# Maxima over segments of a graph attention layer: taken in three pieces inside the steps of the loop, where they had been one block at each part's end

## The edit

The block `maxima(m)` is cut in three (`k` = 0, 2, 4), each at the end of one of VectorE's steps, and TensorE's two crossings (`ends` and `carries`, `k` = 1, 3) stand at the beginning of the steps between. Piece 0 of part m comes at step 19 + 16 m and piece 4 at step 23 + 16 m, the last step before the iteration in `hooks`. TensorE no longer waits for the block's end; it waits only until the carries were read (`carries_read`) before its next transpose into that bank. ScalarE's exponentials stay where they were. The two preparations of the loop, `film` and `breaks`, run one iteration earlier.

```diff
--- before.py
+++ after.py
@@ -239,6 +239,14 @@
 
         LAG = sz.part_iters + 1
         hooks = [m * sz.part_iters + LAG for m in range(PARTS)]
+
+        PART_STEPS = sz.part_iters * UNROLL
+        PIECES_FROM = LAG * UNROLL - 5
+
+        def piece(i, u):
+
+            m, k = divmod(i * UNROLL + u - PIECES_FROM, PART_STEPS)
+            return (m, k) if 0 <= m < PARTS and k < 5 else (None, None)
 
         def layer0_steps(eng, fn, hook=None):
 
@@ -412,6 +420,7 @@
         hop_out = sem("hop_out")
         exp_in = sem("exp_in")
         exp_out = sem("exp_out")
+        carries_read = sem("carries_read")
         w_made = sem("w_made")
         w_free = sem("w_free")
         w_next = sem("w_next")
@@ -1182,14 +1191,21 @@
                     last = nc.tensor.matmul(dst, lhs, rhs, start=True, stop=True)
                 last.then_inc(hop_out, 1)
 
+            def ends(m):
+                pe.wait_ge(s["grp_copied"], (m + 1) * sz.chunk)
+                wait(pe, w["grp_copied"], m * sz.chunk - 1)
+                hop((FMAX[:, sz.span - 1:sz.span], ident[:, :], ENDS[:, 0:P]), (FMAX2[:, 0:1], ident[:, :], ENDS[:, P:2 * P]))
+
             def carries(m):
-                pe.wait_ge(s["grp_copied"], min((m + 1) * sz.chunk + 1, sz.groups))
                 wait(pe, w["grp_copied"], m * sz.chunk)
-                hop((FMAX[:, sz.span - 1:sz.span], ident[:, :], ENDS[:, 0:P]), (FMAX2[:, 0:1], ident[:, :], ENDS[:, P:2 * P]))
                 hop((CLINE(2), small[0:1, 3:4], CARRIES[:, 0:1]), (CLINE(3), small[0:1, 3:4], CARRIES[:, 1:2]))
-                pe.wait_ge(exp_in, m + 1)
 
             def step(i, u, scores, messages):
+                m, k = piece(i, u)
+                if k == 1:
+                    ends(m)
+                if k == 3:
+                    carries(m)
                 q, slot, turn, v = at(i, u, -1)
                 if scores and valid(q):
                     pe.wait_ge(s["st_made"], q + 1)
@@ -1219,6 +1235,8 @@
                         wait(pe, s["grp_copied"], i * 2 - 1 + (u > 0))
                     else:
                         wait(pe, s["grp_copied"], sz.groups)
+                    if i in hooks and u == 0:
+                        pe.wait_ge(carries_read, hooks.index(i) + 1)
                     nc.tensor.transpose(AEP, ATS[:, (v // 4) % 2, :], ident[:, :]).then_inc(w["grp_turned"], 1)
                 q, slot, turn, v = at(i - LAG, u, -3)
                 if messages and valid(q):
@@ -1229,10 +1247,10 @@
                     pe.wait_ge(w["grp_copied"], hooks.index(i) * sz.chunk + 1)
                     pe.wait_ge(s["grp_copied"], min(i * 2, sz.groups))
                     hop((CLINE(5), CLINE(4)[:, 24:24 + HEADS], HOP[:, 0:HEADS]))
-                if isinstance(i, int) and i == LAG - 1 and u == UNROLL - 1:
+                if isinstance(i, int) and i == LAG - 2 and u == UNROLL - 1:
                     for n in range(2):
                         hop(*((BRKC[:, n * PARTS + k:n * PARTS + k + 1], ident[:, :], BREAKS[:, k * P:(k + 1) * P]) for k in range(PARTS)))
-            layer0_steps(pe, step, carries)
+            layer0_steps(pe, step)
             pe_proj(pe, 1)
             pe_degree(pe)
             pe.wait_ge(mixed["settled"], TURNS_ALL)
@@ -1956,43 +1974,48 @@
                         c(v_.tensor_copy(BRK.rearrange("o m k (h t) -> o (m k) h t", h=HEADS)[:, n * PARTS:(n + 1) * PARTS, :, 1:GROUP + 1],
                                          BREAKS.rearrange("o (x t h) -> o x h t", t=GROUP, h=HEADS)))
 
-            def maxima(m):
-
-
-                dve.wait_ge(s["grp_copied"], (m + 1) * sz.chunk)
-                wait(dve, exp_out, m)
+            def maxima(m, k):
+
                 at_m = AT[:, m % 2, :, :].rearrange("p g e -> p (g e)")
                 ahead, behind = flags[:, m, 0:sz.span], flags[:, m, 1:sz.span + 1]
-
-
-                c(v_.tensor_tensor_scan(FMAX, ahead, at_m, 2 * NEG, ALU.add, ALU.max))
-                c(v_.tensor_tensor_scan(FMAX2[:, ::-1], behind[:, ::-1], at_m[:, ::-1], 2 * NEG, ALU.add, ALU.max))
-                hop()
-                c(v_.tensor_copy(TOP.rearrange("o k (h t) -> o k h t", h=HEADS)[:, :, :, 1:GROUP + 1],
-                                 ENDS.rearrange("o (k t h) -> o k h t", k=2, h=HEADS)))
-                c(v_.tensor_copy(lines(top[0])[:, :, 0:1], carry))
-                c(v_.tensor_tensor_scan(run[0], BRK[:, m, 0, :], top[0], 4 * NEG, ALU.add, ALU.max))
-                c(v_.tensor_tensor_scan(run[1][:, ::-1], BRK[:, m, 1, ::-1], top[1][:, ::-1], 4 * NEG, ALU.add, ALU.max))
-                for k in range(2):
-                    c(v_.tensor_copy(CLINE(2 + k).rearrange("o (t h) -> o h t", h=HEADS), lines(run[k])[:, :, 2 * k:2 * k + GROUP]))
-                dve.sem_inc(hop_in, 1)
-                hops[0] += 1
-                if m:
-
-                    c(v_.tensor_tensor(shift.unsqueeze(2), carry, lines(run[1])[:, :, 1:2], ALU.max))
-                    c(v_.tensor_tensor(shift.unsqueeze(2), carry, shift.unsqueeze(2), ALU.subtract))
-                    c(v_.tensor_scalar(CLINE(4)[:, 32:33], flags[0:1, m, 0:1], -1.0, None, ALU.is_ge))
-                    c(v_.tensor_scalar(shift, shift, CLINE(4)[:, 32:33], None, ALU.mult))
-                    dve.sem_inc(scale_in, 1)
-                c(v_.tensor_copy(carry, lines(run[0])[:, :, GROUP:GROUP + 1]))
-                dve.wait_ge(hop_out, hops[0])
-                c(v_.tensor_copy(small[:, 1:3], CARRIES))
-                c(v_.tensor_tensor_scan(FMAX, ahead, at_m, small[:, 1:2], ALU.add, ALU.max))
-
-                fb, bb = FMAX[:, ::-1], behind[:, ::-1]
-                c(v_.tensor_tensor_scan(fb, bb, fb, small[:, 2:3], ALU.add, ALU.max))
-                c(v_.tensor_tensor(FMAX, at_m, FMAX, ALU.subtract))
-                dve.sem_inc(exp_in, 1)
+                if k == 0:
+                    dve.wait_ge(s["grp_copied"], (m + 1) * sz.chunk)
+                    wait(dve, exp_out, m)
+                    c(v_.tensor_tensor_scan(FMAX, ahead, at_m, 2 * NEG, ALU.add, ALU.max))
+                    c(v_.tensor_tensor_scan(FMAX2[:, ::-1], behind[:, ::-1], at_m[:, ::-1], 2 * NEG, ALU.add, ALU.max))
+                    dve.sem_inc(hop_in, 1)
+                    hops[0] += 1
+                if k == 2:
+                    wait(dve, w["grp_copied"], m * sz.chunk)
+                    dve.wait_ge(hop_out, hops[0])
+                    c(v_.tensor_copy(TOP.rearrange("o k (h t) -> o k h t", h=HEADS)[:, :, :, 1:GROUP + 1],
+                                     ENDS.rearrange("o (k t h) -> o k h t", k=2, h=HEADS)))
+                    c(v_.tensor_copy(lines(top[0])[:, :, 0:1], carry))
+                    c(v_.tensor_tensor_scan(run[0], BRK[:, m, 0, :], top[0], 4 * NEG, ALU.add, ALU.max))
+                    c(v_.tensor_tensor_scan(run[1][:, ::-1], BRK[:, m, 1, ::-1], top[1][:, ::-1], 4 * NEG, ALU.add, ALU.max))
+                    for n in range(2):
+                        c(v_.tensor_copy(CLINE(2 + n).rearrange("o (t h) -> o h t", h=HEADS), lines(run[n])[:, :, 2 * n:2 * n + GROUP]))
+                    dve.sem_inc(hop_in, 1)
+                    hops[0] += 1
+                    if m:
+
+                        c(v_.tensor_tensor(shift.unsqueeze(2), carry, lines(run[1])[:, :, 1:2], ALU.max))
+                        c(v_.tensor_tensor(shift.unsqueeze(2), carry, shift.unsqueeze(2), ALU.subtract))
+                        c(v_.tensor_scalar(CLINE(4)[:, 32:33], flags[0:1, m, 0:1], -1.0, None, ALU.is_ge))
+                        c(v_.tensor_scalar(shift, shift, CLINE(4)[:, 32:33], None, ALU.mult))
+                        dve.sem_inc(scale_in, 1)
+                    c(v_.tensor_copy(carry, lines(run[0])[:, :, GROUP:GROUP + 1]))
+                if k == 4:
+                    dve.wait_ge(s["grp_copied"], min((m + 1) * sz.chunk + 1, sz.groups))
+                    dve.wait_ge(hop_out, hops[0])
+                    c(v_.tensor_copy(small[:, 1:3], CARRIES))
+                    dve.sem_inc(carries_read, 1)
+                    c(v_.tensor_tensor_scan(FMAX, ahead, at_m, small[:, 1:2], ALU.add, ALU.max))
+
+                    fb, bb = FMAX[:, ::-1], behind[:, ::-1]
+                    c(v_.tensor_tensor_scan(fb, bb, fb, small[:, 2:3], ALU.add, ALU.max))
+                    c(v_.tensor_tensor(FMAX, at_m, FMAX, ALU.subtract))
+                    dve.sem_inc(exp_in, 1)
 
             def rescale(m):
 
@@ -2120,13 +2143,16 @@
                     dve.wait_ge(ps[1]["rows_added"], hooks.index(i) * sz.chunk * GROUP)
                     rescale(hooks.index(i))
                     dve.sem_inc(rescaled, 1)
-                if isinstance(i, int) and i == 1 and u * PIECE < NS:
+                if isinstance(i, int) and i == 0 and u * PIECE < NS:
                     film(u)
-                if isinstance(i, int) and i == LAG - 1:
+                if isinstance(i, int) and i == LAG - 2:
                     breaks(u)
+                m, k = piece(i, u)
+                if k is not None:
```

(3 more changed lines are left out.)

## What the kernel has to compute

```python
def _L0_gnn_ref(x, ..., ntype, src, dst):
    ...
    kw = jnp.einsum('ehd,hdo->eho', k[src], rel_att)
    a = jnp.einsum('eho,eho->eh', kw, q[dst]) * rel_pri * inv_sqrt_d
    m = jnp.einsum('ehd,hdo->eho', v[src], rel_msg)
    amax = jax.ops.segment_max(a, dst, num_segments=N)
    ae = jnp.exp(a - amax[dst])
    asum = jax.ops.segment_sum(ae, dst, num_segments=N)
    attn = ae / asum[dst]
    h_agg = jax.ops.segment_sum(m * attn[..., None], dst, num_segments=N).reshape(N, H * Dh)
    ...
```

## Where the time went without the edit

| what | value |
|---|---|
| time, median of 3 runs | 6067.45 us (6057.18 to 6073.34) |
| span of the profiled execution, first to last instruction | 6161.0 us |
| mean granted TensorE clock in it | 0.690 |
| TensorE matmul busy | 3191.4 us (52%) |
| VectorE busy | 3117.9 us (51%) |
| ScalarE busy | 1481.9 us (24%) |
| GpSimd busy | 3362.6 us (55%) |
| maxima blocks, first scan of the first and of the last | 343.0 and 1773.7 us |

### Its profile

One profiled execution on the slowest core, in us unless ns is written; L12 is line 12 of the kernel. 1 busy time (PEld: TensorE's weight loads), 2 busy tenths in 40 slices (PEclk: granted clock), 3 DMA queues, 4 the chain that ended last, 5 costly groups with the idle time before them and its releaser, 6 DMA issues. The chain is left out here.

```text
span 6161.0 us, 68348 instructions
## 1 busy us (share of the span) xinstructions
PE 3191.4 (52%) x15785; PEld 2633.2 (43%) x15785; DVE 3117.9 (51%) x8346; ACT 1481.9 (24%) x2846; POOL 3362.6 (55%) x3531
## 2 busy tenths in 40 slices
PE   6434434434454444444445777777777535443333
PEld 4334434333354333333334656566565434433333
DVE  6546555555587555534443555555555435433333
ACT  2212222222212000001112444444444311111112
POOL 2545555555512666666663555555555466666664
PEclk9566676767666555556667888888888755556555
DMA  3555655656641111112224555555555411111111
GB/s 87 140 153 161 169 163 161 172 160 169 165 112 39 44 46 45 46 49 56 56 56 80 134 132 135 134 136 133 134 138 134 86 47 48 48 48 48 49 48 38
DMA packets 533657, 616.10 MB, mean 100 GB/s; under 512 B 95885, under 2 KB 418126, under 8 KB 533264
## 3 DMA queue, kind: packets, MB, share of 16 engines
q0 software_dynamic: 141168, 347.22, 21.5%
q1 hardware_dynamic: 392096, 264.52, 16.7%
HBM read 527.32 MB, written 84.05 MB: 99 GB/s over the span
## 5 line engine op out<-in xcount | busy, mean ns | idle before, releaser
L815 POOL DMA_INDIRECT G<-tab,SRC x2640 | 2522.5, 956 | 2081.6 <-issue 788.3
L1611 DVE TENSOR_TENSOR ACCR<-ACCR,PSA 128x128 f32 (+2 forms) x3488 | 1115.0, 320 | 1424.9 <-remote 843.0
L1058 PE MATMUL PSA<-G,S 128*128 128x128 f32 x3326 | 781.3, 400 | 849.9 <-issue 667.9
L1058 PEld LDWEIGHTS PSA<-G,S 128*128 128x128 f32 x3326 | 681.5, 298 | 928.4 <-issue 918.6
L881 POOL DMA_INDIRECT G<-tab,MV x783 | 741.3, 947 | 406.0 <-issue 224.0
L1058 PE MATMUL PSA<-FLG,S 128*128 128x256 f32 x1760 | 543.1, 463 | 294.7 <-DVE FLG L2203 284.3
L1199 PE MATMUL PB<-QTR,ST 128*128 x1792 | 354.8, 361 | 597.7 <-DVE SCR L2099 409.6
L1058 PEld LDWEIGHTS PSA<-FLG,S 128*128 128x128 f32 x1760 | 395.7, 232 | 513.0 <-DVE FLG L2203 379.8
L1199 PEld LDWEIGHTS PB<-QTR,ST 128*128 128x128 f32 x1792 | 313.1, 263 | 631.7 <-issue 629.9
L1594 DVE TENSOR_TENSOR S<-PB,REL 128x512 f32<-128x512 f32 x664 | 455.1, 686 | 6.4 <-issue 0.9
L2203 DVE TENSOR_TENSOR FLG<-G,PB 128x512 f32<-128x512 f32 x220 | 150.6, 684 | 537.0 <-ACT PB L1428 449.8
(11 more groups left out here) (416 smaller groups left out, 4295.7 us busy)
## 6 DMA issues: line engine op xcount, KB each, us to landing
mvd<-G SPq DMA_DIRECT2D x224, 256.0 KB
MV<-mvd SPq DMA_DIRECT2D x224, 256.0 KB
SCR<-in_ea_t SPq DMA_DIRECT2D x880, 64.0 KB
G<-tab,SRC POOLq DMA_INDIRECT x2640
S<-relt SPq DMA_DIRECT2D x224, 128.0 KB
SCR<-reld SPq DMA_DIRECT2D x220, 128.0 KB
G<-tab,MV POOLq DMA_INDIRECT x783
tab<-SCR SPq DMA_DIRECT2D x57, 128.0 KB
```

The lines of the kernel that those rows point to most:

```text
L815: nc.gpsimd.indirect_dma_start(out=rows[:, slot, j, :], out_offset=None, in_=table, in_offset=bass.IndirectOffsetOnAxis(ap=SRC[:, k:k + 1] ...
L1058: last = nc.tensor.matmul((PSA if banks is None else banks)[:, par, j, 0:width], S[:, slot, j, :], rhs(j), start=True, stop=True)
L1611: v_.tensor_tensor(rows, rows, banks[:, par, j, 0:width], ALU.add).then_inc(s["rows_added"], 1)
```

## Measured

The edit saved 1.1% of the run time.

| | median us | runs | ratio to before, 95% interval |
|---|---|---|---|
| before | 6066.15 (6057.18 to 6073.34) | 4 | |
| after | 5998.85 (5992.53 to 5999.91) | 4 | 0.9886 [0.9869, 0.9903] |

The kernel is 67.3 us faster, 1.1%. Its profiled execution has a span of 5990.7 us beside a time of 5992.5 us. The profiled execution of before (6161.0 us) is some 95 us above the timed ones, so the 170 us between the two pages must not be read as the gain.

What follows compares the result with a forecast made beforehand. The prediction took the first layer's loop to be bound by a ring-slot round trip that VectorE's block interrupts; winning 40 to 100 us of GpSimd's idle time, less a few for colder crossings, gave 6005 us, between 5935 and 6062.

Steps and rivals of the forecast that it cites:

- The bound: First layer's loop, 343 to 1784 us: neither VectorE nor GpSimd is full; VectorE waits 464.2 us, GpSimd 431.3 us.
- round trip of four ring slots: First layer's loop: slot freed, four gathers of 0.95 us with 0.30 us between (5.0 us), landing, product.
- The size: GpSimd's 8 to 12 us idle at a block, less some 5 us usual wait: 3 to 7 us a part, 40 to 100 us.
- The upper bound: VectorE's whole block in the loop saved: at most 11.3 us, 14 times, 158 us.
- The crossings: VectorE's block: 0.84 us idle inside and about 1.0 us behind it, taken as saved.
- The floor: Least gain in the loop: 1.8 us idle time a part, 14 times, 25 us.
- The few us for colder crossings: Crossings now inside the loop's steps run colder, taking a few us off the gain.
- The fill: Film and break pieces one iteration earlier only shift work within the loop's start: near zero.
- The other side: In-order waits stop TensorE and ScalarE three times a part: 28 us slower, 6095 us; chance of slower 0.07.
- VectorE's "remote" waits: First layer's loop: VectorE's 464.2 us of waits, taken to be for gathered rows.

## Afterwards

### Why the prediction was right

Forecast were 6005 us, between 5935 and 6062, faster with 0.77; measured were 5998.85 us.

**The bound.** The step was that neither VectorE nor GpSimd is full in this loop, that both wait in turns in a round trip of four ring slots, and that VectorE's block, read as 11.3 us, is a pause in it. This held. The main cause of the gain is that VectorE's block no longer keeps it from its steps in one stretch. The block was 9.4 us of work and an idle time at its first crossing on TensorE; cut into pieces of 2.5 to 3.6 us, the work falls into waits that VectorE has anyway, and the idle time at the crossing is gone. With all pieces put in one place again, but TensorE not held to their end, the kernel took as long as before (ratio 1.0007, interval to 1.0023). With 137 us of useless scans added to the new kernel, all of a part's ten us in a row, it was slower than before (1.0065); with the same scans one to a step it was as fast as the new kernel (0.9882 against 0.9886). In this loop the time is decided by how long VectorE is held in one stretch, and not by how much work it has in all.

**The size.** The sum took GpSimd's 8 to 12 us of idle time at a block, held 5 of it to be the ordinary wait, and won 3 to 7 us a part. In a profile of the old block with a span near the timed runs, GpSimd's waits for VectorE in the loop came to 366.5 us, in the new kernel to 309.5 us: 57 us or 4.1 a part, and the time fell by 67 us or 4.8 a part. The term was well sized, with some luck in the two blocks that it was read from, a long one and a short one. In that profile GpSimd's wait beside a block was 8.5 us in the mean (13 blocks), and all its other waits 3.3 us, as after the change. The upper bound, the whole block or 158 us, held with much room. A block's work need not cost its whole length: running three of its scans twice added 52 us of work and 37 us of time (24 to 52 by its interval).

**The crossings.** The floor was counted as 0.84 us of idle time at the first crossing and about 1.0 us behind the block, 1.8 us a part or 25 us. This term was read wrongly in both halves, and the forecast did not hang on it. The 0.84 us are the shortest such wait of the 14. The block before it in the same trace stood idle 7.90 us there, and lasted 17.3 us:

```profile
1032.93 0.41 DVE L1971 COPY ACCR<-PB 1x256 f32<-1x256 f32 x1 [7.90 <-remote]
```

Over all parts VectorE waited 64.4 us at this crossing in the profile read beforehand, and in the one with a span near the timed runs 35.3 us:

```profile
L1971 DVE COPY ACCR<-PB x14: 413/414/415, 340.8 to 1728.6; 1x256 f32<-1x256 f32 x14
  remote: 24.5, 6
  PE PB L1182: 9.5, 7
  issue: 1.3, 1
```

In the new kernel VectorE waits at neither crossing in any of the 14 parts, save 2.4 us once. The idle time behind the block was not won: in the part looked at, 0.70 and 0.77 us stand behind the first and the third piece. How the 67 us divide between the idle time at the crossing and the work held in one stretch is not shown, since with the pieces in one place again the crossing's wait was there too (54.8 us). That work alone is enough to cost time is shown by the scans in a row, which have no crossing in them. The few us for colder crossings are not seen: the matmuls of either crossing took 0.417 and 0.347 us in the median with the block and after.

**The fill.** Moving the film and break pieces one iteration earlier was put near zero; moved alone, they gave a ratio of 0.9999 (0.9984 to 1.0013). In the profiles of before and after the loop's first message product came 15 us sooner, and this alone would have misled.

**The other side.** The forecast's way to a slower kernel was that TensorE and ScalarE, which work in order, now stop three times a part and lose 28 us more than is saved. They do stop: in the new kernel TensorE waited 51.7 us in all for the first piece and 71.7 us for the middle one. But it cost nothing on balance, as the time fell. SyncE's waits for ScalarE's one-hots, which stood behind the exponentials, went from 59.3 us in the profile with the old block to 7.0, while its waits for gathered rows rose from 260.5 to 316.6 us.

**What was wrong in it.** The prediction took VectorE's "remote" waits for waits for gathered rows. They are not that. The waits in question stand before the instruction that adds a message sum, and this instruction waits for TensorE, not for a gather; the product that does need the gathered rows stood idle only 2.2 us in all between 343 and 1784 us, and never for a gather. SyncE issues the store of a quad only when that quad's gather is in. In the kernel before, the store of the quad that VectorE multiplied at 1108.53, after a wait of 10.34 us, had been issued at 1088.62, 19.9 us earlier. Counting quads the same way through the loop, the product at the end of each remote wait of over 5 us came 11.5 to 28.0 us behind the issue of its own quad's store before, and 12.6 to 23.1 us after. The rows lay ready. The forecast did not hang on this: it needed only that the waits would be there with or without VectorE's extra work.

### What to carry to other kernels

In a software-pipelined loop in which no engine is full, ask for each block of work how long it holds its engine in one stretch against what the rings hold, and not how much it adds to the total: here 10 us in a row, right behind a piece of 3.6 us, cost 109 us over 14 parts, and the same 10 us in eight slices cost nothing that could be measured. To learn whether a stretch has such slack, add useless work of the same kind, once in a row and once in slices. And take the gain from the supplier's (here GpSimd's) extra idle time at the block, less what it waits in calm stretches: read at two blocks, that gave 40 to 100 us for 67 measured. Read it at all blocks, for here the block's length varied from 10.3 to 17.3 us with the wait at its crossing.

### What the runs showed that was not expected

The loop has a rhythm of its own. VectorE takes three or four quads at 3.2 us each and then rests (8.7 us in the mean, 51 times in the profile with the old block), and ScalarE rests with it and starts again within about 0.1 us. The page of the profile names no releaser but "remote". In the kernel before, around 1097 to 1108 us:

```profile
1097.40 1.11 PE L1058 MATMUL PSA<-SCR,S 128*128 128x137 f32 x8
...
1107.41 0.22 ACT L1381 COPY SCR<-SCR 128x32 f32<-128x32 f32 x1 [12.09 <-remote]
1107.52 0.30 DVE L1611 TENSOR_TENSOR ACCR<-ACCR,PSA 128x137 f32 x1 [10.34 <-remote]
```

Both instructions wait for TensorE's message sums, whose last matmuls stand in the trace as ended at 1098.5, nine us earlier; the trace has the update of the semaphore that both wait for at 1107.38. The Trainium skill, page "Perfetto Trace Analysis", section "Summary: the profiler window per engine type", says that for TensorE the profile reports an estimated end. That fits a TensorE which really ended later than its records say, but nothing here shows it, and what holds it for nine us stays open. It was not tried. The wait of up to 7.9 us at the old block's first crossing is named "remote" as well and may be the same rest, met inside the block. These waits before the message sums total 442.5 us with the block, 353.6 us in the new kernel and 231.3 us with ten more us of work a part in slices, which fits an end that VectorE's extra work does not delay. They are the next thing to look for in this loop.
